# Masked cross-attention stage of a two-layer perceiver kernel: another order of work on VectorE and TensorE, and another PSUM bank for the tail transpose

## What was changed

On VectorE, in every batch, the maxima of the next batch's first half now come ahead of the reciprocals of this batch's second half. Once for each four batches, `own_rows` moves behind the second maxima and the next reciprocals. On TensorE `last_turned` moves from behind the first transposes to behind the second ones and writes bank 4 in place of bank 5, and `last_added` moves into the next batch's step, ahead of its first transposes. The amount of work is the same.

```diff
             def last_turned(b, t):
-                pe.wait_ge(sem("d_pTa"), b)
+                pe.wait_ge(sem("d_pTv"), b + 1)
                 pe.wait_ge(sem("d_pl"), b)
-                pe.transpose(bank[5][0:16, 0:P], d_pl[t], ident).then_inc(sem("d_plt"), 1)
+                pe.transpose(bank[4][0:16, 0:P], d_pl[t], ident).then_inc(sem("d_plt"), 1)
...
                 if left > 0:
                     scores(n, jn, tb, 0)
+                if j in (5, 9):
+                    last_added(tb + j // 4 - 1, j // 4 - 1, turn)
                 transposed(b, j, 0, first)
-                if j in (4, 8):
-                    last_turned(b, j // 4 - 1)
                 if left > 0:
                     scores(n, jn, tb, 1)
                 if not first:
                     averages(b - 1, j - 1, tb)
+                transposed(b, j, 1, first)
                 if j in (4, 8):
-                    last_added(tb + j // 4 - 1, j // 4 - 1, turn)
-                transposed(b, j, 1, first)
+                    last_turned(b, j // 4 - 1)
...
             def step(b, j, tb, left, first):
-                reciprocals(b, j, 1)
                 if left > 0:
                     maxima(b + 1, j + 1, 0)
+                reciprocals(b, j, 1)
                 out_of_bank_4(b, j)
-                if j in (4, 8):
-                    own_rows(tb + j // 4 - 1)
                 if left > 0:
                     maxima(b + 1, j + 1, 1)
                     reciprocals(b + 1, j + 1, 0)
+                if j in (4, 8):
+                    own_rows(tb + j // 4 - 1)
                 if j in (5, 9):
                     own_blocks(tb + j // 4 - 1, j // 4 - 1)
```

More of the change, by code:

```diff
@@ L1217, in d_pe @@
             pe.wait_ge(sem("d_pl"), B)
-            pe.transpose(bank[5][0:16, 0:P], d_pl[1], ident).then_inc(sem("d_plt"), 1)
+            pe.transpose(bank[4][0:16, 0:P], d_pl[1], ident).then_inc(sem("d_plt"), 1)
             last_added(NT - 1, 1, NT // 2 - 1)
@@ L1290, in own_rows @@
                 dve.tensor_tensor(d_plm.rearrange("p (b n) -> p b n", b=4),
-                                  bank[5][0:16, 0:P].unsqueeze(1).broadcast_to([16, 4, P]),
+                                  bank[4][0:16, 0:P].unsqueeze(1).broadcast_to([16, 4, P]),
                                   const("ownrow")[0:16, :].unsqueeze(2).broadcast_to([16, 4, P]), ALU.mult)\
```

## The computation

```python
x = x + _L1_xattn_ref(_layernorm(x), ctx_1024, ctx_1024, mask, w_q, b_q, w_k, b_k, w_v, b_v, w_o, b_o)

def _L1_xattn_ref(q, k, v, mask, w_q, b_q, w_k, b_k, w_v, b_v, w_o, b_o):
    qh, kh, vh = (split_heads(a @ w + b) for ...)        # 16 heads of width 8
    scores = jnp.einsum('bhqd,bhkd->bhqk', qh, kh) / jnp.sqrt(8.0)
    scores = jnp.where(mask, -1e9, scores)
    attn = jax.nn.softmax(scores, axis=-1)               # over 257 keys
    out = jnp.einsum('bhqk,bhkd->bhqd', attn, vh)
    return out.transpose(0, 2, 1, 3).reshape(q.shape[0], -1, 128) @ w_o + b_o
```

## Where the time went without the edit

| | |
|---|---|
| time, median of 3 runs | 1038.74 us (1037.97 to 1042.19) |
| the profiled execution: its time; its span | 1042.19 us; 1040.3 us |
| busy over the span: PE, DVE, ACT, POOL | 74%, 62%, 46%, 39% |
| the stage's loop, in the profile | about 420 to 645 us |
| 480 to 510 us: PE, DVE, ACT, POOL busy | 27.88, 22.16, 21.07, 24.49 of 30 us |
| 480 to 510 us: granted TensorE clock | 1.00 |
| starts of the first transposes (L1158) of five successive batches | 503.84, 508.14, 511.42, 515.23, 518.51 us |

### One profiled run, no edit

The page is one execution under the profiler, slowest core; times in us unless marked ns, Lnnn a source line. Parts: engine busy times, 40 slices in busy tenths (PEclk is TensorE's granted clock), DMA queues, the critical chain, the costliest instruction groups (busy, mean ns, idle before and its releaser), DMA issues.

```text
span 1040.3 us, 17371 instructions
## 1 busy us (share of the span) xinstructions
PE 766.3 (74%) x5978; PEld 470.5 (45%) x5987; DVE 647.4 (62%) x1361; ACT 474.8 (46%) x1049; POOL 405.2 (39%) x476
## 2 busy tenths in 40 slices
PE   4986477778476565999999998479998665606885
PEld 2653132236364462555555554313332464505775
DVE  4345999988815676677777776624345898722332
ACT  3656765534256563666766766023325131301111
POOL 3006366661100004888888887100000232154553
PEclk9998699999798776999999999689888757657998
DMA  9624930005388600333333332000003000017872
GB/s 262 245 76 123 235 112 1 0 1 180 120 249 244 193 16 1 87 107 114 107 107 107 107 107 77 1 0 10 11 10 86 28 2 3 1 69 255 271 256 87
DMA packets 64758, 105.76 MB, mean 102 GB/s; under 512 B 7914, under 2 KB 47980, under 8 KB 64448
## 3 DMA queue, kind: packets, MB, share of 16 engines
q1 hardware_dynamic: 59888, 83.79, 27.6%
q0 software_dynamic: 4816, 21.26, 5.9%
HBM read 72.35 MB, written 33.14 MB: 101 GB/s over the span
## 4 chain that ended last, share of the span: by engine, by line
PE 27%; DVE 14%; issue 13%; POOL 13%; DMA 6%; ACT 4%; POOLq 1%; SPq 1%; DVEq 0%; ACTq 0%
PE psum L1438 7%; POOL arena L1107 6%; POOL arena L1099 4%; PE psum L1796 3%; DMA arena<-sorted 3%; PE psum L546 3%; DVE arena L1663 2%; PE psum L1458 2%; DMA keys<-ring 2%; PE psum L550 2%; DVE ln_st L210 2%; PE psum L1806 1%; POOL sorted L1745 1%; DVE arena L1669 1%; PE psum L1499 1%
## 5 line engine op out<-in xcount | busy, mean ns | idle before, releaser
L1239 ACT ACTIVATE arena<-psum,arena 128x257 f32<-128x257 f32 x256 | 119.1, 471 | 69.7 <-DVE arena L1273 69.7
L1107 POOL TENSOR_TENSOR arena<-arena 128x512 f32<-128x512 f32 x128 | 133.1, 1040 | 41.2 <-DVE arena L1280 41.2
L227 POOL TENSOR_TENSOR ln_rstd<-ln_var,neg_half 128x4 f32<-128x4 f32 x32 | 32.5, 1015 | 259.2 <-DVE ln_var L215 259.2
L600 POOL TENSOR_TENSOR arena<-arena 128x1024 f32<-128x1024 f32 x32 | 75.4, 2358 | 55.8 <-DVE arena L769 35.2
L1273 DVE TENSOR_REDUCE arena<-psum 128x2 f32<-128x514 f32 x128 | 87.9, 688 | 13.6 <-PE psum L1148 13.0
L1158 PE MATMUL psum<-constants,arena 128*128 128x128 f32 x512 | 85.0, 289 | 15.5 <-POOL arena L1107 13.3
L1148 PE MATMUL psum<-ring,arena 64*128 64x257 f32 x512 | 91.5, 435 | 4.2 <-POOL arena L1099 2.7
L1425 POOL TENSOR_TENSOR arena<-arena 128x1024 f32<-128x1024 f32 (+3 forms) x16 | 19.3, 1208 | 182.7 <-DVE arena L1669 182.7
L1158 PEld LDWEIGHTS psum<-constants,arena 128*128 128x128 f32 x512 | 54.5, 142 | 64.3 <-POOL arena L1107 45.0
L769 DVE TENSOR_TENSOR_SCAN arena<-arena,psum 128x1024 f32<-128x1024 f32 x32 | 73.2, 2286 | 2.8
L1438 PE MATMUL psum<-ring,weights 128*128 128x512 f32 (+2 forms) x128 | 69.1, 672 | 7.1 <-ACT ring L1578 5.4
(11 more groups left out here) (289 smaller groups left out, 1722.8 us busy)
## 6 DMA issues: line engine op xcount, KB each, us to landing
ring<-keys SPq DMA_DIRECT2D x64, 386.0 KB, 3.0
arena<-in_ctxT SPq DMA_DIRECT2D x16, 516.0 KB, 4.4
keys<-ring SPq DMA_DIRECT2D x16, 516.0 KB, 9.9
ring<-in_ctxT SPq DMA_DIRECT2D x16, 516.0 KB, 4.1
keys<-ring SPq DMA_DIRECT2D x64, 129.0 KB, 3.8
keys<-ring SPq DMA_DIRECT2D x8, 512.0 KB, 4.9
keys<-v_tok SPq DMA_DIRECT2D x8, 512.0 KB, 4.9
sorted<-blank SPq DMA_DIRECT2D x1, 2967.0 KB, 11.6
```

What stands on the lines that cost most here:

```text
L600: pool.tensor_tensor(b_hc[q % 4], b_c[q % 4], b_h[q % 2], ALU.mult).then_inc(sem("b_hc"), 1)
L1107: pool.tensor_tensor(d_p[j % 2][:, cs, 0:KB * P], d_p[j % 2][:, cs, 0:KB * P], d_rs[j % 2][:, cs].unsqueeze(2).broadcast_to([P, 2, KB * P] ...
L1239: ins = act.activation(d_p[j % 2][:, c, 0:K2], bank[c][:, 0:K2], ACT.Exp, bias=d_nmax[j % 2][:, c:c + 1], accum_out=d_sum[j % 2][:, c:c + 1])
```

## A guess before measuring

It took round trips between engines, not TensorE's busy rows, to set a batch: about 4.78, 3.28, 3.93 and 3.44 us, 0.76 us more for each of about 15 tiles, 11 us, giving 1050 us, range 1042 to 1057.

## Measured

Change in run time: +0.91%.

| | before | changed |
|---|---|---|
| time, median of 11 runs | 1037.97 us (1034.51 to 1042.19) | 1046.96 us (1042.53 to 1054.25) |
| ratio | | 1.0091, 95% interval 1.0065 to 1.0116 |
| profiled execution: time; span | 1042.19; 1040.3 us | 1044.23; 1042.3 us |
| DVE L1273 (maxima), idle until scores came, whole page | 13.0 us | 48.7 us |
| POOL L1107 and L1114 (normalisation, gathering of the 257th key), idle until reciprocals came | 42.0 us | 48.7 us |

A forecast was written before the change was run, and what follows sets the result against it.

The forecast's parts named there:

- The new loop on VectorE: Second reciprocals behind the next first maxima wait for scores; the round trip takes 3.44 us against 3.28 for a plain batch.
- The tail of a tile: Second transposes, tail transpose, VectorE's 0.67 us and the added matmul precede the next first transposes; batch of about 4.78 us.
- VectorE's 0.67 us: VectorE's work at a tile's end, between tail transpose and added matmul, which the next first transposes wait for.
- The heads' pick: Batch where VectorE's own-heads pick ends, releasing maxima first and the reciprocal after them: about 3.93 us.
- The sum for the stage: Four batches make 15.43 us a tile, 0.76 us more for each of about 15 tiles, 11 us.
- The rival: Second maxima no longer delayed, added matmul fills TensorE's wait, tile loses idle 1.04 us: about 1024 us; faster had 0.10.
- other stages keep their time: Outside the changed stage nothing moves, and no matmul, copy or byte is taken away or added.

## Afterwards

### Why the kernel got slower, and where the prediction held

The main cause is the order on VectorE, and with it the order at the end of a tile (four batches): both put a ready piece of work behind a wait, and so closed longer round trips between the engines. On VectorE a reciprocal whose input was ready ran 1.03 us late, behind maxima that waited for scores, and GpSimd and then TensorE waited for it. With both parts the attention stage took 250.9 us against 239.8, 11.1 us more, and the whole kernel 1046.96 us against 1037.97, a ratio of 1.0091 (1.0065 to 1.0116). VectorE's reordering alone made the stage 5.9 us longer, and the move of the tail alone 4.4 us.

- The new loop on VectorE. The prediction said that the reciprocals of a batch's second half, now behind the maxima of the next batch's first half, would wait for scores, and that the loop of scores, maxima, reciprocal, second normalisation, second transposes and scores again would take 3.44 us where a plain batch took 3.28. It held: the plain batch behind the heads' pick took 3.43 us, and the loop in the trace 3.42, with every step within 0.02 us of the one in the sum. With this reordering alone two tiles took 30.17 us against 29.39, and VectorE waited 76.3 us for scores over the kernel against 13.0. With the whole change and the second normalisation cut from 1.04 to 0.61 us, plain batches fell back to 3.28 us and two tiles from 30.91 to 29.56 us, while the same cut without the change left two tiles at 29.39 us. That shows that this instruction is in the loop that sets the pace only in the new order.
- The tail of a tile. The prediction put the second transposes, the tail transpose, the spread on VectorE and the added matmul in a row ahead of the next first transposes, and that batch at 4.78 us. It held: 4.79 and 4.86 us, against 4.30 and 4.37. But VectorE's 0.67 us is not what it costs, since TensorE computes the next scores meanwhile: from scores to the added matmul it was 0.84 us, about 0.2 more than scores take otherwise. The other 0.28 us are a wait that the prediction gave no term of its own. The added matmul had stood ahead of the second transposes and filled TensorE's time until the second normalisation was done; without it TensorE waits there. With the second normalisation cut, that batch took 4.38 us. With the tail moved alone it took 4.58 and 4.65 us, and two tiles 29.95 us against 29.39.
- The heads' pick. Its batch was put at 3.93 us, since VectorE would take the maxima first when it came back; it took 3.92 us against 3.81, and in the trace GpSimd gets the reciprocal 0.60 us later than it could. With the tail moved alone it stayed at 3.81.
- The sum for the stage, 0.76 us for a tile and 11 us in all, held: 1.52 us for two tiles, and 11.1 and 11.5 us in two pairs of profiles.
- The rival was that the second maxima would no longer stand behind VectorE's 0.67 us and that the added matmul would fill a wait of TensorE, for 1024 us. It failed because the batch with the added matmul had kept TensorE going already, with no wait above 0.12 us. There was nothing in it to be filled, and with the change TensorE's idle time ahead of its transposes grew from 15.5 to 26.6 us over the kernel.
- The step that missed is that other stages keep their time. The stretch from the end of the attention stage to the first scatter of the expert stage was 1.4 to 1.9 us shorter with the change in both pairs of profiles, and the recurrent block in it took 93.0 us against 96.1 and 96.0, with the low clock at another place. It is no effect of the new order as such: with the new order and the normalisation cut, that block took 95.9 us. What the clock follows stays open. The predicted 11.3 us are about 2 us above the 9.0 between the medians (9.4 by the ratio), but inside the interval of the ratio, which runs from 6.7 to 12.0 us. So that the total came out at 1050 us for 1046.96 says less than the times of the single batches do.

The profiled executions first seemed to speak against it, since their spans differed by 2.0 us only. The expert stage, which the change doesn't touch, took 84.2 and 76.5 us in two executions of the same kernel. So a single pair of spans can hide a change of 9 us, and the stretch that was changed has to be read by itself.

### What to carry to other kernels

In a pipeline over several engines, write down the loop from an instruction back to itself one batch later, with the handovers from the trace, and compare it with the pace: an instruction that is moved behind another inherits its wait, and a busy share of 93% on TensorE (27.88 of 30 us) did not stop a loop over three engines, TensorE, VectorE and GpSimd, from setting the pace. A small producer (here a reciprocal of 0.16 us) whose input is ready goes ahead of a long consumer whose input may be late. Work that needs a hop to another engine and back costs what sticks out of the independent work beside it: 0.67 us on VectorE, beside scores of 0.70 us on TensorE, cost about 0.2 us for each tile. And before a matmul is moved, ask which wait it fills where it stands; here the place that it left cost 0.28 us.

### What the runs showed of the hardware

- Inside the attention stage, timing repeats to some hundredths of a microsecond: two tiles took 29.38 to 29.41 us all through the loop in two executions, and 30.90 to 30.92 with the change. The expert stage of the same kernel took 76.5 to 84.2 us from one execution to another.
- The granted clock some 100 us after the changed stage differed in two of two profiles each, 0.77 against 1.00, though the program there is the same; 20 us later it was the other way round, 0.97 and 0.98 against 0.82 and 0.83. The Trainium skill, "TensorE: Matmul & The Clock Gate", section "What's actually happening", ties the lower of the two rates (1.2 against 2.4 GHz) to how little TensorE was busy of late. The trace doesn't show that here: in the kernel before, the clock was 0.67 and 0.65 of full speed in 750 to 755 and 755 to 760 us, a mean of the two rates, with TensorE busy for 5.00 of 5 us in both and for 18.64 of the 20 us from 731 to 751. Eight matmuls (L1438) that take 3.70 us at full clock took 5.16 us from 755.58 us on. The cause stays open.
